# Attention heads divided in channel layout, with transfers in place of head and output transposes

**Trace summary.** The page is one execution under the profiler, slowest core; times in us unless marked ns, Lnnn a source line. Parts: engine busy times, 40 slices in busy tenths (PEclk is TensorE's granted clock), DMA queues, the critical chain, the costliest instruction groups (busy, mean ns, idle before and its releaser), DMA issues.

```text
span 1138.8 us, 18621 instructions
## 1 busy us (share of the span) xinstructions
PE 1062.7 (93%) x6936; PEld 724.2 (64%) x6936; DVE 714.5 (63%) x1069; ACT 625.7 (55%) x979; POOL 377.9 (33%) x314
## 2 busy tenths in 40 slices
PE   5759999999998889999999999999999999989968
PEld 2127877787865434666666576666667666647768
DVE  1256877676577787656666756766666666664242
ACT  0126777767565666645646646555564664564431
POOL 0014457455540742213312412331422242232243
PEclk9968999999998999999999999999999999999989
DMA  9991111100311432311311221121131122100000
GB/s 338 411 268 62 38 38 38 38 19 19 112 40 54 155 88 71 94 38 48 117 52 38 85 73 55 68 77 39 48 124 44 45 90 73 48 10 2 19 10 20
DMA packets 50137, 88.36 MB, mean 78 GB/s; under 512 B 9144, under 2 KB 21432, under 8 KB 47808
## 3 DMA queue, kind: packets, MB, share of 16 engines
q1 hardware_dynamic: 45568, 82.97, 22.3%
q10 hardware_dynamic: 4480, 4.20, 1.5%
HBM read 63.79 MB, written 23.09 MB: 76 GB/s over the span
## 4 chain that ended last, share of the span: by engine, by line
PE 66%; DVE 3%; ACT 3%; issue 3%; POOL 1%; POOLq 0%; ACTq 0%; DVEq 0%
PE fill_pair L81 13%; PE bank L1303 11%; PE fill_pair L82 10%; PE fill_pair L83 10%; PE score_pair L1291 8%; PE score_pair L1272 5%; PE bank L1311 2%; ACT probs L1550 1%; PE score_pair L81 1%; PE score_pair L83 1%; PE score_pair L82 1%; DVE act_t_lo L1720 1%; PE bank L1333 1%; DVE maxes L1694 1%; PE bank L419 1%
## 5 line engine op out<-in xcount | busy, mean ns | idle before, releaser
L1694 DVE TENSOR_REDUCE maxes<-score_pair 128x2 f32<-128x1024 f32 x238 | 291.6, 1226 | 195.2 <-PE score_pair L1272 194.3
L1550 ACT ACTIVATE probs<-score_pair 128x1024 f32<-128x1024 f32 x250 | 255.4, 1023 | 201.3 <-PE score_pair L1291 201.2
L1859 POOL TENSOR_TENSOR hid_lo<-full_c,hid_hi 128x512 fp32r<-128x512 f32 x64 | 83.3, 1301 | 266.9 <-ACT hid_hi L1573 266.9
L81 PE MATMUL fill_pair<-act_t_hi,wt_hi 128*128 128x256 f32 x512 | 156.9, 306 | 1.4 <-DVE act_t_hi L1671 1.4
L82 PE MATMUL fill_pair<-act_t_lo,wt_hi 128*128 128x256 f32 x512 | 145.3, 284 | 0.0
L83 PE MATMUL fill_pair<-act_t_hi,wt_lo 128*128 128x256 f32 x512 | 145.0, 283 | 0.0
L1303 PE MATMUL bank<-probs,v 128*32 128x512 f32 x1024 | 137.3, 608 | 0.3 <-ACT probs L1550 0.2
L81 PEld LDWEIGHTS fill_pair<-act_t_hi,wt_hi 128*128 128x128 f32 x512 | 98.1, 192 | 59.8 <-issue 57.2
L1291 PE MATMUL score_pair<-stack_q,stack_k 49*128 49x512 f32 x500 | 124.4, 494 | 6.4 <-ACT probs L1550 6.2
L81 PE MATMUL score_pair<-up_hi,h_hi 128*128 128x512 f32 x256 | 105.9, 414 | 2.2 <-POOL h_lo L884 2.2
L83 PE MATMUL score_pair<-up_hi,h_lo 128*128 128x512 f32 x256 | 101.2, 395 | 0.0
(11 more groups left out here) (184 smaller groups left out, 2012.2 us busy)
## 6 DMA issues: line engine op xcount, KB each, us to landing
qk_scratch<-split SPq DMA_DIRECT2D x32, 512.0 KB, 2.8
stack_q<-qk_scratch SPq DMA_DIRECT2D x192, 64.0 KB, 2.2
stack_k<-qk_scratch SPq DMA_DIRECT2D x192, 64.0 KB, 2.2
stage<-wdd_t SPq DMA_DIRECT2D x8, 1024.0 KB, 8.9
stage<-wdu_t SPq DMA_DIRECT2D x8, 1024.0 KB, 11.8
xt<-x_t SPq DMA_DIRECT2D x8, 512.0 KB, 3.9
xres<-x SPq DMA_DIRECT2D x8, 512.0 KB, 5.1
wt_raw<-pieces SPq DMA_DIRECT2D x8, 512.0 KB, 4.4
```

The costliest lines, as they stand in the source:

```text
L81: pe.matmul(out, left[0], right[0], start=start, stop=False)
L1550: act.activation(probs[:, t % 2, 2 * jj:2 * jj + 2, :], pair[:, :, :], ACT.Exp, scale=DH ** -0.5).then_inc(exp_ready, 1)
L1694: dve.tensor_reduce(out[:, :, 4 * jj + t], pair[:, :, :], axis=AX.X, op=ALU.max).then_inc(max_ready, 1)
L1859: pool.tensor_tensor(out, value, hi, ALU.subtract)\
```

**Old kernel.**

| what | value |
| --- | --- |
| median of 3 runs (lowest, highest) | 1139.6 us (1138.02, 1141.12) |
| profiled execution, its span | 1140.72 us, 1138.8 us |
| busy: TensorE, VectorE, ScalarE, GpSimd | 1062.7, 714.5, 625.7, 377.9 us |
| TensorE, head transposes (128 of 128 columns) | 20.9 us busy, 286 ns each |
| TensorE, output transposes (64 of 128 columns) | 10.0 us busy, 285 and 272 ns each |
| TensorE waits for the output's low part (`act_t_lo`), 430 to 930 us | 2.4 and 2.0 us |
| VectorE, `v` copied from `v_next` | 5.2 us busy, 7 times |
| transfers scratch to stacks | 384 of 64 KB, 2.2 us from issue to landing |

**Task.**

```python
q, k, v = (split(x @ W.T) for W in (W_q, W_k, W_v))        # (b, 16 heads, 512, 16)
attn = softmax(scale * einsum('bnqd,bnkd->bnqk', q, k), axis=-1)
o = einsum('bnqk,bnkd->bnqd', attn, v)
o = o.transpose(0, 2, 1, 3).reshape(b, l, dm)
x = x + a_alpha * (o @ W_o.T)
x = x + f_alpha * swiglu(ada_rmsnorm(x, t, ...), gate_w, hidden_w, out_w, out_b)
```

**Modification.** The values get 16 columns of ones beside each head's 16 channels, so the product gives every head's sum in 16 rows, one beside each channel. The copied bank is moved by transfers within the core's memory into `numerators` and `sums`, both with channels on the partitions; VectorE takes reciprocals of `sums` in quarters and multiplies. This is already the layout that the output projection needs, so head and output transposes are gone. The low part of the first half is made by GpSimd instead of VectorE, values have one buffer for even and one for odd batches with no copy between them, and `probs` has three buffers of two heads in place of two of four. Queries and keys are stored in a layout that lets each group's stack be loaded in two transfers instead of twelve, for which the projection's weight columns are reordered. Several steps of the schedule move by one to three places.

```diff
-    ENTRY_T, QK, V = (2, 3), (7, 8, 9, 10), (11, 12)
-    OUT_T, WO, EXIT_T = 4, (5, 6), (11, 12)
+    ENTRY_T = lambda b: (2, 3) if b == 0 else (1, 2) if b == 1 else (0, 1)
+    QK = lambda b: (7, 8, 9, 10) if b == 0 else (5, 8, 9, 10) if b == 1 else (4, 5, 8, 9)
+    V = lambda b: (11, 12) if b < 2 else (10, 11)
+    SPLIT_O, WO, NORM_C, EXIT_T = (4, 5), (6, 7), (10, 11), (11, 12)
+    INVERT = lambda b: ((22, 23, 24, 25) if b == 0 else (21, 22, 22, 23), (2, 3, 3, 4))
+    TIMES = lambda b: (25 if b == 0 else 23, 5)
...
             def load_stacks(b, g):
-                for which, dst, parts in ((0, stack_q[g], (0, 0, 1)), (1, stack_k[g], (0, 1, 0))):
-                    for a in range(2):
-                        for i, hl in enumerate(parts):
-                            r = 64 * a + DH * i
-                            rows = src[:, which, a, hl, 32 * g:32 * g + 32, :]
-                            sp.dma_start(dst[r:r + DH, :, :].bitcast(F32),
-                                         rows.rearrange("o (p r) t -> r (o p) t", r=DH))\
-                              .then_inc(stack_in[g], DMA)
+                for a in range(2):
+                    src = scratch[b, a][:, :, :, 2 * g:2 * g + 2, :]
+                    sp.dma_start(k.stack[g][64 * a:64 * a + 3 * DH, :, :, :].bitcast(F32)
+                                 .rearrange("p w j t -> p w (j t)"),
+                                 src.rearrange("w s r j t -> (s r) w (j t)"))\
+                      .then_inc(stack_in[g], DMA)
...
+            def move_heads(b, g):
+                c, r = g // 2, 64 * (g % 2)
+                sp.wait_ge(ht_ready, b * 4 + g + 1)
+                wait(sp, heads_ready, b * 2 + c)
+                for to, own in ((0, DH), (2 * DH, 5 * DH)):
+                    sp.dma_start(sums[r + to:r + to + 2 * DH, :], heads_t[own:own + 2 * DH, :])\
+                      .then_inc(sums_in, DMA)
+                wait(sp, o_lo[c], b)
+                for to, own, n in ((0, 0, DH), (DH, 3 * DH, 2 * DH), (3 * DH, 7 * DH, DH)):
+                    sp.dma_start(numerators[r + to:r + to + n, c, :],
+                                 heads_t[own:own + n, :]).then_inc(heads_in, DMA)
...
                 for j in range(4):
-                    h = 4 * g + j
-                    last = pe.matmul(PV[32 * j:32 * j + 32, :], v[:, t, VW * h:VW * h + 32],
-                                     probs[:, t % 2, j, :], start=t == 0, stop=t == TT - 1)
+                    h, n = 4 * g + j, b * STEPS + 8 * g + 2 * t + j // 2
+                    own = v[b % 2][:, t, h // 2, h % 2:h % 2 + 2, :]
+                    last = pe.matmul(PV[32 * j:32 * j + 32, :], own.rearrange("p a c -> p (a c)"),
+                                     probs[:, n % 3, j % 2, :], start=t == 0, stop=t == TT - 1)
...
-            def head_transposes(b, g):
-                pe.wait_ge(ht_ready, b * 4 + g + 1)
-                claim("T", heads_ready, b * 4 + g + 1)
-                for t in range(TT):
-                    last = pe.transpose(T[:, t * P:(t + 1) * P], heads_t[:, t * P:(t + 1) * P],
-                                        k.ident[:, :])
-                last.then_inc(heads_mm, 1)
-            def out_transposes(b, c):
-                pe.wait_ge(heads_ready, b * 4 + 4)
-                claim(("T", 0)[c], o_lo, b * 2 + c + 1)
-                transposes(OUT_FILL[c], heads, c, o_mm)
...
-            def divide_heads(b, g):
-                view = T[:, :].rearrange("p (t j r) -> p t j r", t=TT, r=32)
-                dve.reciprocal(inverse[:, :, :], view[:, :, :, DH]).then_inc(inv_ready, 1)
-                out = heads[:, :, 4 * DH * g:4 * DH * (g + 1)]
-                dve.tensor_tensor(out.rearrange("p t (j r) -> p t j r", j=4),
-                                  view[:, :, :, 0:DH],
-                                  inverse[:, :, :].unsqueeze(3).to_broadcast([P, TT, 4, DH]),
+            def invert(b, c, quarter):
+                if quarter == 0:
+                    dve.wait_ge(sums_in, (b * 4 + 2 * c + 2) * 2 * DMA)
+                part = sums[:, quarter * P:(quarter + 1) * P]
+                dve.reciprocal(part, part).then_inc(inv_ready, 1)
+            def divide_heads(b, c, half=None):
+                part = tokens(half)
+                dve.tensor_tensor(numerators[:, c, part], numerators[:, c, part], sums[:, part],
                                   ALU.mult).then_inc(heads_ready, 1)
...
+            def rest_o(b, c):
+                pool.wait_ge(o_hi, b * 2 + c + 1)
+                rest(act_t[1][:, c, :], numerators[:, c, :], act_t[0][:, c, :], o_lo[c])
```

More of the change, by code:

```diff
@@ L143, in allocate @@
         k.relu_lo = sb("relu_lo", [P, L], F32R, mlp)
[L144 to L147, removed]
+    k.stack = [sb(f"stack{g}", [P, 2, 2, L], F32R) for g in range(NH // 4)]
     with ExitStack() as early:
@@ L151, in allocate @@
         k.gelu = sb("gelu", [P, 2, 512], F32, mlp)
[L152 to L156, removed]
+    k.probs = sb("probs", [P, 3, 2, L], F32)
+    k.numerators = sb("numerators", [P, DC, L], F32)
     with ExitStack() as mlp:
         k.full = sb("full", [P, DC, 2 * P], F32, mlp)
+        k.wdb = sb("wdb", [P, NB, DC * BN], F32, mlp)
         k.xt = sb("xt", [P, DC, L], F32, mlp)
     k.heads_t = sb("heads_t", [P, L], F32)
-    k.heads = sb("heads", [P, TT, D], F32)
+    k.v = [sb(f"v_{n}", [P, TT, NH // 2, 3, DH], F32) for n in ("even", "odd")]
     with ExitStack() as early:
@@ L283, in half_piece, with raw_piece, split_piece @@
         return t[:, :, :].rearrange("p g n -> p (g n)")[:, n * HP:(n + 1) * HP]
+    def raw_piece(n):
+        if n == 2 * G_QKVO:
+            return k.qk_raw[:, :].rearrange("p (x h r) -> p x h r", x=8, r=DH)
+        return half_piece(k.wt_raw, n)
+    def split_piece(t, n):
+        part = half_piece(t, n)
+        if n == 2 * G_QKVO:
+            part = part.rearrange("p (x r h) -> p x h r", x=8, r=DH)
+        return part
     def sync(sp, attention):
@@ L999, in transformer @@
     nc, bank = k.nc, k.bank
-    stack_q, stack_k, probs, v_next, v = k.stack_q, k.stack_k, k.probs, k.v_next, k.v
-    heads_t, heads, split = k.heads_t, k.heads, k.split
+    probs, v = k.probs, k.v
+    stack_q = [t[:, 0, :, :] for t in k.stack]
+    stack_k = [t[:, 1, :, :] for t in k.stack]
+    heads_t, numerators, sums, split = k.heads_t, k.numerators, k.sums, k.split
     xn_a = split[:, 0].rearrange("p (t d) -> p t d", t=TT)
@@ L1115, in store_qk @@
                 sp.wait_ge(qk_lo, b * 4 + n + 1)
[L1116 to L1119, removed]
+                which, a = divmod(n, 2)
+                dst, own = scratch[b, a, which], split[:, a]
+                both = dst[0:3:1 + which][0:2]
+                sp.dma_start(both.rearrange("s r p t -> (r p) s t"),
+                             own.rearrange("q (s t) -> q s t", s=2)).then_inc(qk_out[a], DMA)
+                sp.dma_start(dst[2 - which].rearrange("r p t -> (r p) t"), own[:, 0:L])\
+                  .then_inc(qk_out[a], DMA)
             def load_stacks(b, g):
@@ L1178, in body @@
                     load_ffn(3)
+                early = sum(step < 8 for step in QK(b))
                 if entry:
-                    for n in range(4):
+                    for n in range(early):
+                        store_qk(b + 1, n)
+                if attend:
+                    move_heads(b, 0)
+                if entry:
+                    for n in range(early, 4):
                         store_qk(b + 1, n)
@@ L1409, in body @@
                         max_transpose(*((b, g + 1) if g < 3 else (b + 1, 0)))
[L1410 to L1413, removed]
+                    if entry and step in ENTRY_T(b):
+                        entry_transposes(b + 1, ENTRY_T(b).index(step))
                     if leave:
-                        if step == OUT_T:
-                            out_transposes(b - 1, 0)
-                            out_transposes(b - 1, 1)
                         if step in EXIT_T:
@@ L1430, in body @@
                     if entry:
[L1431 to L1434, removed]
+                        if step in QK(b):
+                            project_qk(b + 1, QK(b).index(step))
+                        if step in V(b):
+                            project_v(b + 1, V(b).index(step))
             def attention(b, u, place):
@@ L1554, in copy_heads, with split_o @@
                 act.wait_ge(pv_mm, b * 16 + g * 4 + 4)
-                wait(act, heads_mm, b * 4 + g)
+                wait(act, sums_in, (b * 4 + g) * 2 * DMA)
+                wait(act, heads_in, (b * 4 + g) * 3 * DMA)
                 act.activation(heads_t[:, :], PV[:, :], ACT.Copy).then_inc(ht_ready, 1)
-            def split_o(b, c):
-                act.wait_ge(o_mm, b * 2 + c + 1)
+            def split_o(b, c, half=None):
+                part = tokens(half)
+                act.wait_ge(heads_ready, b * 2 + c + 1 + (half or 0))
                 wait(act, hid_mm, b * 8)
```

(85 more changed lines are left out.)

156 lines of the change are left out of this document (79 added, 77 removed).

**After the run.** The edit hardly moved the run time (+0.47%).

The kernel after takes 1144.19 us (median of 15 runs, 1140.3 to 1149.47) against 1138.33 us (15 runs, 1136.6 to 1141.36). The ratio is 1.0047, 95% interval 1.0037 to 1.0058: between 5 and 6 us slower. The profiled span went from 1138.8 to 1143.7 us.

A forecast was written before the change was run, and what follows sets the result against it. TensorE was taken to bound the kernel where the change acts. From 1139.6 us: 23 less for transposes, 3 less for waits, 3 more for reciprocals, 1 less in the tail gave 1115.6; predicted 1116 us, range 1105 to 1128.

The forecast's parts named there:

- net of -24 us: Whole kernel: the four terms together, 1139.6 - 23 - 3 + 3 - 1 = 1115.6 us.
- a gain of 1 us: All terms but the removed transposes: 3 us less waits, 3 us more for VectorE, 1 us less tail.
- Removed transposes, minus 23 us: TensorE, all 8 batches: 48 groups of head and output transposes removed, 21 to 31 us, taken as 23.
- the first one: TensorE bounds where the change acts, so what leaves its queue shortens the time; busy over 98% between 530 and 830 us.
- Waits for the output's low part, minus 3 us: TensorE's 4.4 us of waits for the low part mostly go, as it no longer holds a PSUM bank: 3 us.
- Reciprocals, plus 3 us: VectorE: eight 128-column reciprocals a batch, 0.87 us each, can delay the next scores: 0.4 us a batch, 3 us in all.
- strongest way to a slower end: Every batch: reciprocals or late transfers hold back maxima and projections over 4 us, 33 us in all, about 1146 us; slower 0.06.
- Tail, minus 1 us: Tail: transfers and two reciprocals replace transposes while the previous batch's output product runs; output projection begins 1 us earlier.

**Why the prediction was wrong.**

It forecast 1116 us and a chance of 0.91 for faster; the kernel took 1144.2 us against 1138.3 us before, over 5 us slower. The sum's net of -24 us failed in two steps of nearly equal weight. Removing the transposes was worth 9 us and not 23, and all the rest of the change cost 14.5 us where the sum had a gain of 1 us. Both numbers come from one kernel: with the 192 removed transposes put back as dead work it took 1153.1 us, against 1138.6 us for the kernel before beside it.

**The main cause.** The reciprocals on VectorE and the transfers that feed them cost 8.5 us together: with both taken out the kernel took 1135.7 us in place of 1144.2. They delay maxima, and the transfer of maxima, so that TensorE waits where the steps are thinly filled, in batches 0 and 1, which have none or only part of a previous batch's work beside them. In batch 0 of the kernel after TensorE waited 2.0 us for a maximum and 1.8 us for the transferred maxima (0.3 us in the kernel without the transfers of heads), in batch 1 twice 0.9 us for maxima. Without both, batch 0 took 65.9 us in place of 69.8 and batch 1 took 94.1 us in place of 95.9. Batch 7, which has no next batch beside it, took 88.3 us after and 84.7 us without both, but 84.3 us in an execution where both were in place, so its part is not shown. In the five full batches the same work is nearly free: 0.8 us came back for 33.6 us less of VectorE's work. With cheap reciprocals alone the kernel took 1139.9 us, without the transfers alone 1145.2, so how the 8.5 us divide between the two is not shown.

**The granted clock.** The sum had no term for it. In batches 0, 1 and 7 TensorE spent 33.5 us at 1.2 GHz after against 6.6 us before (from the granted clock of each stretch of one execution each), behind waits of 0.4 to 1.8 us, as in batch 1: 2.5 of 9.8 us idle and then 10.2 us at 0.50. In the kernel with the 192 transposes put back, TensorE has the same instructions in these batches as before the change. They took 12.9 us longer there (254.1 against 241.2 us), of which 7.4 us were busy time (233.5 against 226.1 us) and 5.5 us idle, in one execution each. So slower matmuls and not only waits fill these 12.9 us, though what the clock costs was not separated from the waits in front of it. Among executions of one kernel the clock of the whole run tells little. In the 15 runs of after, a run took 0.35 us more for each further us at 1.2 GHz (correlation 0.88), with cheap reciprocals 0.10 us in 10 runs, without reciprocals and transfers 0.03 us in 10 runs, and for the kernel before nothing in 19 runs. With both taken out the mean granted clock was 0.982 against 0.981 after, so the 8.5 us came back without a rise of that mean. The Trainium skill, "TensorE: Matmul & The Clock Gate", Terms, reckons the penalty as half of the time at half clock; by that rule, as an estimate, 27 us more would cost 13 us. All four slopes lie below it.

**Removed transposes, minus 23 us.** The size was right as work, 0.41 us for four, 19.8 us for all. As time it was not: 9 us, namely 9.7 us for the 120 of batches 2 to 6, and nothing beyond scatter in batches 0, 1 and 7. The step that failed is the first one, that what leaves TensorE's queue shortens the time, read from windows of the full batches alone and applied to all eight. Part of it failed in the full batches too: a fifth of their 12.3 us of transposes came back as waits.

**Waits for the output's low part, minus 3 us.** They did not go. In batches 2 to 6 TensorE's waits rose from 3.6 to 7.6 us: 3.1 us for the low part, which now stands behind a product and one step before its use, 2.7 us for a PSUM bank that the leaving batch's modulation still reads, and 1.8 us for exponentials, held up among others by squares that the change moved ahead of one.

**Reciprocals, plus 3 us.** Their length was forecast well (0.87 us, measured 0.925), and so was VectorE's rise of 4 us a batch (311.5 to 331.9 us in five batches), but not their cost: 0.4 us in every batch was charged, and together with the transfers they cost 8.5 us. The prediction reckoned with a batch of 105 us and so with a step of 3.3 us, into which two reciprocals and a maximum would fit. The windows before give 94.1 us for a full batch, 2.9 us a step, less than the 3.1 us of the three (twice 0.925 and 1.22 us). In batch 0, 66.1 us before, a step has 2.1 us, what one reciprocal and one maximum need. The prediction's strongest way to a slower end, reciprocals or late transfers that hold back maxima, named this mechanism and 1146 us, but with a chance of 0.06 and in every batch; here it acted in the thin ones. That its 1146 us lies near the measured 1144 is luck: it charged 33 us for the delays and took the 23 us of the transposes as earned.

**Tail, minus 1 us.** It went from 66.2 to 66.5 us.

**Left over.** Of the 14.5 us that the rest of the change costs, some 6 us remain without reciprocals and transfers: that kernel is only 2.7 us faster than before. Its batch 1 takes 94.1 us against 90.4 before. Neither giving batch 1 the steps of the full batches (1144.1 us in all) nor dead transposes in its thin steps (1144.3 us) helped, and what holds it stays open. Stacks in two transfers in place of twelve are not part of the answer: with twelve the kernel took 1144.9 us.

**What to carry to other kernels.**

Read the waits and windows of the first and last stages by themselves: an engine that is busy 99% in the full stages can idle 13% of the time where there is less to interleave (8.7 of 66.1 us in batch 0 before the change), and work taken from it there gave nothing that could be measured here. Before work is moved to another engine or to a transfer, look at the stage with the shortest steps and ask what stands behind it in that queue. Work that leaves the bounding engine is worth at most its start-to-start time, less the slack of the second engine, which a kernel with the removed work put back as dead work measures directly. And compare a short stage in several executions before its few us are explained.

**What the hardware showed that was not expected.**

In the kernel whose reciprocals were replaced by products, a VectorE product of one tile and a constant, 128x128 within SBUF, took 0.21 us alone and 2.37 us when it started 0.08 us behind a 2.36 us GpSimd operation with two SBUF inputs: it ended with it. Another, started at 415.00 us within such an operation that ran from 413.55 us for 2.38 us, took 1.02 us and ended with it too. In the kernel after, a reciprocal of the same tile that started at 414.75 us, within a GpSimd operation of the same kind that ran from 413.30 us for 2.38 us, took its usual 0.94 us. The Trainium skill, "SBUF — State Buffer", section "SBUF: two separate sides", says that VectorE in a two-port mode and GpSimd take a shared pair of ports for a whole instruction, and that the other then blocks. The product agrees with it, 2.37 against 2.36 us, and so does the reciprocal if it uses one port pair, which no run here shows directly.

TensorE's clock fell with short gaps only: the longest idle time in the 11 us ahead of the fall in batch 1 was 0.97 us, between matmuls and transposes. And 192 more transposes left the mean granted clock of the whole run where it was, 0.981 in 4 runs against 0.981 in 15, though the single runs scatter from 0.973 to 0.987.
